# Reload of x, the opening's turn of maxima and a turn of the second norm, in other places

## The chip, the cores and the metric

The kernel runs on all 8 cores of one Trainium2 chip. Each core has two of the 16 batch elements and all the weights, and the cores exchange nothing. The time is that of one execution in microseconds on the device, up to the end of the slowest core. A core has TensorE (matrix products and transposes, into PSUM), VectorE, ScalarE, GpSimd and SyncE (SP, which issues every DMA here).

## The reference

A transformer layer with adaptive norms, on x of 16 x 512 x 512 floats, 16 heads of width 32, and a feed-forward width of 2048:

```python
xn = modulate(layernorm(x, ln1_w, ln1_b), cond @ wt_attn + bt_attn)
q, k, v = (xn @ wq + bq), (xn @ wk + bk), (xn @ wv + bv)      # split into 16 heads of 32
attn = softmax(q @ k.T / sqrt(32))
x = x + (merge_heads(attn @ v) @ wo + bo)
xn = modulate(layernorm(x, ln2_w, ln2_b), cond @ wt_ffn + bt_ffn)
out = x + (gelu(xn @ w1 + b1) @ w2 + b2)
```

## The kernel before

Every product with weights, and the scores, are taken in three passes over a high and a low part of each operand (`HI`, `LO`), which ScalarE (high) and VectorE or GpSimd (low) split off. The work is one long program, written by hand in order for each engine, with semaphores between them. The order comes from tables of slots: three passes `b` = -1, 0, 1 of 64 slots `tau`. In pass `b` the probabilities of element `b` are computed, while the projections, the scores for the maxima and the norms of the next element (or of the one before) are put between them. Pass -1 is the opening: it has only projections and first scores of element 0. The feed-forward part follows, 32 steps, with its weights coming in by a ring of eight raw buffers.

The steps that the change and its surroundings touch:

- **Scores for the maxima** (`s_ready`, L588): two matmuls of 512 columns per even slot, in `s_pair`, and in the opening in turn with `st_pair`. VectorE reduces each half to a negated maximum (L1009, `max_done`). In the opening a score waits for the reduction three numbers back, elsewhere for the one just before.
- **Turn of maxima** (`turn_maxima`, L550): after eight reductions (a head pair) TensorE transposes the 8 columns of maxima into bank `TR`; ScalarE copies them to `rows` (L798, `neg_copied`), and SP writes them as row 97 of the stacked operands (L1268, `neg_landed`). The probability scores (L571) carry the maxima as that row, and the first of a head pair waits for it. The table `TURNS` holds these turns ("neg"), those of the first norm ("x") and of the second ("f"). In the opening there is one, in slot 56.
- **Loads behind that row on SP** in the opening: half of wt_ffn (L1232, 2 x 512 KB, slot 57), then the stack loads of heads 5 to 7 (L1279, three DMAs of 128 KB for each head).
- **Third key unit of element 0** (L467, unit "k", 0, 2): ScalarE adds its bias and rounds it to `staging` (L744), for which the loads of heads 4 to 7 must have landed; VectorE makes the low part (L964, `qk_lo`). Both free bank `G` for the next unit of v (L477).
- **Probabilities**: L571 into `st_pair`, exponentials on ScalarE (L822, and L818 for both halves at once from step 58 on), sums over pairs of key tiles on GpSimd (`add_pair`, L1173), sums over keys on TensorE in bank `SUM` (`add_keys`, L518), products with v in bank `U` (L503). VectorE transposes bank `SUM` (L973, `sums_turned`), takes reciprocals and normalises.
- **Reload of x** for the residual of element 0: SP, pass 1, slot 2 (L1262, 1 MB, `resid_landed`). GpSimd adds the bias bo to its four tiles (`residual_bias`, L1160), in slots 7, 13, 17 and 21 of `RESID_AT`. The attention output is added later (L944).
- **Turns of the second norm** of element 0: pass 1, slots 42, 43, 45 and 47 (L611, four transposes each). `f_bank` gives the bank: `G` for the first, `TR` for the other three. ScalarE applies the modulation (L782, `ft_copied`) and rounds (L790), VectorE makes the low part (L938). A turn in `TR` waits until the use of `TR` before it is read.
- **First weights of the feed-forward part**: `FW_SPLIT_AT` says in which slot ScalarE rounds them (L723); piece 2 is w1 of step 1, in slot 48. The up-projections of steps 0 and 1 (L537) already run in slots 46 to 61.

Of the kernel before, what the change touches and what calls it, by code (L numbers as in the profile page):

```python
# [47 lines left out]
def conditioned_layer(nc, x, condT_in, vecs, wq, wk, wv, wo, bo, wt_attn, wt_ffn, w1, w2, b2, out):  # L48
# [117 lines left out]
    with ExitStack() as whole:  # L166
# [116 lines left out]


        FW_LOAD_AT = {27: 0, 40: 2, 41: 1, 43: 3, 50: 4, 51: 5, 53: 6, 57: 7, 61: 8, 62: 9}
        FW_SPLIT_AT = {37: 0, 48: 2, 54: 1, 58: 3, 60: 4}
        FIRST_ORDER = [0, 2, 1, 3, 4, 5]
        UP_AT = {46: (0, [0]), 48: (0, [1]), 50: (0, [2]), 52: (0, [3]),
                 53: (1, [0]), 56: (1, [1]), 60: (1, [2]), 61: (1, [3])}
# [17 lines left out]


        MOMENTS_AT, ROWS_AT = 0, {3: 0, 4: 1, 6: 2, 7: 3}
        RESID_AT = {7: 0, 13: 1, 17: 2, 21: 3}  # L310

        NORM2_AT = {34: 0, 38: 1}
        SWITCH = 58


        def f_bank(f):
            return TR if f else G

        def st_banks(m):

# [114 lines left out]
        with nc.Block() as block:  # L435
            @block.tensor
            def _(pe):
# [69 lines left out]
                def add_keys(g, part):  # L507

                    for hp in (2 * g, 2 * g + 1):
                        added(pe, hp, part)  # L510
                    if part == 0:
                        wait(pe, sums_turned, g)
                    if g == 0 and part == 0:
                        wait(pe, v_copied, 2)
                    for y in range(2):
                        for e in range(2):
                            q = 2 * y + e
                            last = pe.matmul(SUM[HD * q:HD * (q + 1), :], ones_quad[:],  # L518
                                             (y_sums[:, e, :] if y else x_sums[:, part, e, :]),
                                             start=(part == 0), stop=(part == 1))  # L520
                    last.then_inc(sums_done, 1)
# [31 lines left out]
                def one_pass(b, live):  # L553
                    if b == 0:
                        pe.wait_ge(ones_done, 2)
                    for tau in range(64):
# [18 lines left out]
                            if 2 * m in SUMS_AT:  # L575
                                add_keys(*SUMS_AT[2 * m])
                        for when, kind, rel, n in TURNS:
                            if kind == "neg" and when == tau and when % 2 == 0 and rel in live:
                                turn_maxima(b + rel, n, 64 * b + when)
                        rel, h = (t + 4) // NH, (t + 4) % NH  # L580
                        if rel in live and tau % 2 == 0:
# [12 lines left out]
                        for i, (when, kind, rel, n) in enumerate(TURNS):  # L594
                            if when != tau or rel not in live or (kind == "x" and b == -1):
                                continue
                            if kind == "neg":
                                if when % 2:
                                    turn_maxima(b + rel, n, 64 * b + when)
                            else:  # L600
                                rows_done, rows_of, turned = ((z_done, xz, x_turned) if kind == "x"
                                                              else (fz_done, zrows[b + rel], f_turned))
                                wait(pe, rows_done, TT * (b + rel + 1))
                                bank = f_bank(n) if kind == "f" else TR
                                if bank is TR:
                                    wait(pe, *turn_bank_freed(64 * b + when))
                                    wait(pe, mod_summed, 4)
                                else:
                                    wait(pe, v_copied, 4 * NB)
                                for q in range(TT):  # L610
                                    last = pe.transpose(bank[:, q * P:(q + 1) * P], rows_of[:, q, n * P:(n + 1) * P], ident[:])  # L611
                                last.then_inc(turned, 1)
# [616 lines left out]
            def _(sp):  # L1229
# [24 lines left out]
                def one_pass(b, live):  # L1254
                    for tau in range(64):
                        t, s = tau // SUB, tau % SUB
                        if b == -1 and tau == 36:
                            wait(sp, x_turned, KD)
                            sp.dma_start(xz[:], x_v[1]).then_inc(x_landed, DMA)
                        if b == NB - 1 and tau == 2:  # L1260
                            wait(sp, x_turned, KD * NB)
                            sp.dma_start(xz[:], x_v[0]).then_inc(resid_landed, DMA)  # L1262
                        for when, kind, rel, n in TURNS:
# [114 lines left out]
```

## Time and profile before

| | us |
|---|---|
| median of 3 runs | 440.08 (439.67 to 440.5) |
| profiled execution, its time | 441.12 |
| profiled execution, span of the slowest core | 439.6 |
| spans of all cores | 435.7 to 439.6 |
| TensorE busy on the slowest core | 418.4 |
| VectorE, ScalarE, GpSimd busy | 247.8, 189.8, 140.4 |

The profile is of one execution, on core 1 unless another is named; all its times count from that core's first instruction. A busy TensorE is not one at its peak. An engine that waits costs time only if it is on the chain of work that ends last, so the rows further down are read for what ended a wait ("<-") and for how long it was.

### The profile page before, as it was taken

Reading aid. Unit: us, or ns where it says so; the run is one execution under the profiler, and the core shown is the slowest. Engines: PE = TensorE matmul, PEld = TensorE weight load, DVE = VectorE, ACT = ScalarE, POOL = GpSimd, SP = SyncE. Lnnn points to the kernel's source line nnn. Section 1 sums busy time; section 2 is a strip of 40 time slices with the busy share of each in tenths; the row PEclk is TensorE's granted clock in tenths of the full one; section 3 lists DMA queues with packets and bytes.
Section 4 is the critical chain, followed back from the end, with each engine's and each line's share of the span. In section 5 each row is a group of like instructions: output and inputs, shape, how many; then the busy total and the mean of one; then the engine's idle time right before and its main releaser. Section 6 shows DMA issues by size and latency. Waiting matters only on the chain.

```text
span 439.6 us, 7452 instructions; the slowest of 8 cores (435.7 to 439.6 us)
## 1 busy us (share of the span) xinstructions
PE 418.4 (95%) x2098; PEld 295.2 (67%) x2098; DVE 247.8 (56%) x404; ACT 189.8 (43%) x325; POOL 140.4 (32%) x121
## 2 busy tenths in 40 slices
PE   5988999999999989999979999999999999999997
PEld 5766865654565646656734468888888888888885
DVE  3468646568465736556683595445444875554423
ACT  1262336666465534543377954212154533333310
POOL 4036058544334345642854420400512111110000
PEclk9899999999999989999999999999999999999999
DMA  6967875405133450513322436311213453331002
GB/s 177 300 196 168 202 178 137 82 6 121 24 74 74 106 135 14 127 30 75 73 73 64 154 105 201 101 49 54 91 48 98 143 192 97 95 98 48 0 1 95
DMA packets 23351, 45.15 MB, mean 103 GB/s; under 512 B 3472, under 2 KB 3600, under 8 KB 23312
## 3 DMA queue, kind: packets, MB, share of 16 engines
q1 hardware_dynamic: 23312, 44.68, 36.9%
q8 instruction: 19, 0.31, 0.3%
q14 instruction: 20, 0.16, 0.1%
HBM read 29.92 MB, written 2.10 MB: 73 GB/s over the span
## 4 chain that ended last, share of the span: by engine, by line
PE 84%; DVE 4%; DMA 4%; issue 4%; ACT 2%; POOL 2%; SPq 0%; ACTq 0%; DVEq 0%; POOLq 0%
PE ps L537 19%; PE st_pair L665 10%; PE s_pair L665 10%; PE ps L467 8%; PE s_pair L588 7%; PE ps L503 7%; PE st_pair L571 6%; PE ps L420 5%; PE ps L477 5%; PE ps L518 3%; DMA stack<-rows 2%; DMA xz<-x_part 1%; DVE neg_max L1009 1%; POOL y_sums L1173 1%; PE ps L442 1%
## 5 line engine op out<-in xcount | busy, mean ns | idle before, releaser
L1009 DVE TENSOR_REDUCE neg_max<-s_pair 128x1 f32<-128x512 f32 x120 | 77.2, 685 | 60.4 <-PE s_pair L588 59.8
L822 ACT ACTIVATE probs<-st_pair 128x512 f32<-128x512 f32 x116 | 62.8, 594 | 52.9 <-PE st_pair L571 52.3
L1173 POOL TENSOR_TENSOR x_sums<-probs 128x512 f32<-128x512 f32 x32 | 41.5, 1316 | 96.6 <-ACT probs L822 88.6
L872 ACT ACTIVATE hid_full<-ps,vec 128x512 f32<-128x512 f32 x32 | 21.9, 684 | 67.3 <-PE ps L537 62.9
L665 PE MATMUL st_pair<-w_ring,hid 128*128 128x512 f32 x192 | 48.9, 390 | 0.0
L1092 DVE CAST hid<-hid_full 128x512 fp32r<-128x512 f32 x32 | 13.9, 434 | 61.9 <-PE s_pair L665 60.7
L665 PE MATMUL s_pair<-w_ring,hid 128*128 128x512 f32 x192 | 48.8, 389 | 0.0
L537 PE MATMUL ps<-xnT,w_ring 128*128 128x512 f32 x192 | 47.9, 395 | 0.0
L537 PE MATMUL ps<-attnT,w_ring 128*128 128x512 f32 x192 | 46.1, 389 | 0.0
L1173 POOL TENSOR_TENSOR y_sums<-probs 128x512 f32<-128x512 f32 x32 | 41.6, 1321 | 10.4 <-ACT probs L822 7.4
L588 PE MATMUL s_pair<-stack 96*128 96x512 f32 x120 | 43.0, 437 | 1.0 <-DVE neg_max L1009 0.7
L571 PE MATMUL st_pair<-stack 97*128 97x512 f32 x122 | 41.3, 416 | 2.5 <-DMA stack<-rows 2.2
L537 PEld LDWEIGHTS ps<-xnT,w_ring 128*128 128x128 f32 x192 | 35.4, 188 | 10.5 <-issue 3.4
L665 PEld LDWEIGHTS st_pair<-w_ring,hid 128*128 128x128 f32 x192 | 36.0, 188 | 8.3 <-issue 0.8
L588 PEld LDWEIGHTS s_pair<-stack 96*128 96x128 f32 x120 | 19.6, 190 | 32.1 <-issue 30.1
L665 PEld LDWEIGHTS s_pair<-w_ring,hid 128*128 128x128 f32 x192 | 36.0, 188 | 7.5
L537 PEld LDWEIGHTS ps<-attnT,w_ring 128*128 128x128 f32 x192 | 36.0, 188 | 7.5
L503 PE MATMUL ps<-probs,v_op 128*32 128x512 f32 x256 | 35.8, 603 | 1.9 <-ACT heads_raw L758 1.1
L571 PEld LDWEIGHTS st_pair<-stack 97*128 97x128 f32 x122 | 21.0, 192 | 9.8 <-issue 6.4
L1094 DVE TENSOR_TENSOR hid<-hid_full,hid 128x512 fp32r<-128x512 f32 x32 | 23.4, 733 | 3.3
L718 ACT ACTIVATE w_ring<-raw_high 128x512 fp32r<-128x512 f32 x30 | 18.5, 625 | 15.8 <-PE s_pair L665 15.8
L718 ACT ACTIVATE w_ring<-raw 128x512 fp32r<-128x512 f32 x28 | 17.1, 625 | 15.5 <-PE s_pair L665 15.5
(155 smaller groups left out, 569.9 us busy)
## 6 DMA issues: line engine op xcount, KB each, us to landing
stack<-staging SPq DMA_DIRECT2D x84, 128.0 KB, 2.3
raw_high<-w SPq DMA_DIRECT2D x32, 256.0 KB, 2.7
raw<-w SPq DMA_DIRECT2D x31, 256.0 KB, 2.7
wt_raw_attn<-wt_attn SPq DMA_DIRECT2D x4, 512.0 KB, 11.1
xz<-x_part SPq DMA_DIRECT2D x2, 1024.0 KB, 11.6
wt_raw_ffn<-wt_ffn SPq DMA_DIRECT2D x4, 512.0 KB, 7.3
stack<-staging_second SPq DMA_DIRECT2D x12, 128.0 KB, 5.0
xz<-x_part SPq DMA_DIRECT2D x2, 512.0 KB, 7.2
```

Of the source, the lines that this page charges most:

```text
L420: last = pe.matmul(bank[:], r(attnT[:, a, g, n * P:(n + 1) * P]), r(w_o[:, c, g, :]), start=(m == 0), stop=(m == 11))
L467: last = pe.matmul(bank[:], r(w_at[kind][:, a, part, n * P:(n + 1) * P]), r(lnT[bb][:, c, part, :]), start=(part == 0 and j == 0), stop=(p ...
L503: last = pe.matmul(U[HD * q:HD * (q + 1), :], v_op[:, kt, (2 * hp + e) % NH, :], probs[:, 2 * (m % PRING) + e, :], start=(kt == 0), stop=( ...
L537: last = pe.matmul(HB[i % 2][:], r(w1_ring[:, i % FRING, a, k, :]), r(fnT[b][:, d, k, :]), start=(k == 0 and j == 0), stop=(k == KD - 1 an ...
L571: pe.matmul(st_banks(m)[0][e][:], r(stack[0:97, 1, h, kt * P:(kt + 1) * P]), r(stack[0:97, 0, h, :]), start=True, stop=True).then_inc(st_r ...
L588: pe.matmul(s_banks(b + rel, pair)[0][e][:], r(stack[0:96, 0, h % RING, (s + e) * P:(s + e + 1) * P]), r(stack[0:96, 1, h % RING, :]), sta ...
L665: last = pe.matmul(ACC[q][:], r(hid[:, 2 * (i % 2) + a, q * P:(q + 1) * P]), r(w2_ring[:, i % FRING, d, :]), start=(c == 0 and j == 0), st ...
L718: act.activation(r(hi), words, ACT.Copy).then_inc(fw_hi, 1)
L822: act.activation(probs[:, 2 * (m % PRING) + e, :], ST[e][:], ACT.Exp, scale=SCALE).then_inc(full_done, 1)
L1009: dve.tensor_reduce(neg_max[:, h // 2 % 2, h % 2, s + e:s + e + 1], s_banks(bb, (SUB * h + s) // 2)[1][:, e, :], AX.X, ALU.max, negate=Tru ...
L1094: dve.tensor_tensor(r(hid[:, 2 * (i % 2) + LO, :]), hid_full[:, i % 2, :], hid[:, 2 * (i % 2) + HI, :], ALU.subtract).then_inc(hid_lo, 1)
L1173: pool.tensor_tensor(y_sums[:, e, :] if y else x_sums[:, part, e, :], probs[:, 2 * (first % PRING) + e, :], probs[:, 2 * (second % PRING) ...
```

## The change

It leaves every computation and every size as they are. Five things move:

1. In the opening the turn of maxima comes behind the scores of its slot and the part of v that follows them, no longer ahead of them.
2. SP issues the reload of x in slot 5 of pass 1, behind the row of maxima and the stack loads of heads 6 and 7, no longer in slot 2.
3. GpSimd adds bo to it in slots 12, 14, 18 and 22.
4. The third turn of the second norm goes to bank `SUM`. It waits for VectorE's transpose of the sums of group 5 (`sums_turned`), and the key sums of group 6 wait until ScalarE has read the turn (`ft_copied`). The fourth turn, in `TR`, now waits for the reading of the second.
5. ScalarE rounds piece 2 of the feed-forward weights in slot 50 instead of 48, and VectorE splits it one slot behind.

```diff
-        FW_SPLIT_AT = {37: 0, 48: 2, 54: 1, 58: 3, 60: 4}
+        FW_SPLIT_AT = {37: 0, 50: 2, 54: 1, 58: 3, 60: 4}
...
-        RESID_AT = {7: 0, 13: 1, 17: 2, 21: 3}
+        RESID_AT = {12: 0, 14: 1, 18: 2, 22: 3}
...
         def f_bank(f):
-            return TR if f else G
+            return (G, TR, SUM, TR)[f]
...
                     if part == 0:
                         wait(pe, sums_turned, g)
+                        if g == 2 * NG - 2:
+                            wait(pe, ft_copied, 3)
...
                         for when, kind, rel, n in TURNS:
-                            if kind == "neg" and when == tau and when % 2 == 0 and rel in live:
+                            if kind == "neg" and b >= 0 and when == tau and when % 2 == 0 and rel in live:
                                 turn_maxima(b + rel, n, 64 * b + when)
...
                             if kind == "neg":
-                                if when % 2:
+                                if when % 2 or b < 0:
                                     turn_maxima(b + rel, n, 64 * b + when)
...
                                 if bank is TR:
                                     wait(pe, *turn_bank_freed(64 * b + when))
                                     wait(pe, mod_summed, 4)
+                                elif bank is SUM:
+                                    wait(pe, sums_turned, 2 * NG - 2)
                                 else:
                                     wait(pe, v_copied, 4 * NB)
...
-                        if b == NB - 1 and tau == 2:
+                        if b == NB - 1 and tau == 5:
                             wait(sp, x_turned, KD * NB)
                             sp.dma_start(xz[:], x_v[0]).then_inc(resid_landed, DMA)
```

TensorE in the opening, before (the turn is the row with `neg_max`):

```order
L588 MATMUL s_pair<-stack 128x512 [waits max_done] x2
L477 MATMUL ps<-w_v,attnT 128x256 x6
L550 MATMUL ps<-ident,neg_max 8x128 [waits max_done]
L588 MATMUL st_pair<-stack 128x512 [waits stack_landed2,max_done]
L588 MATMUL st_pair<-stack 128x512 [waits max_done]
L477 MATMUL ps<-w_v,attnT 128x256 x6
L588 MATMUL s_pair<-stack 128x512 [waits max_done] x2
```

And now, with the line numbers of the changed kernel:

```order
L590 MATMUL s_pair<-stack 128x512 [waits max_done] x2
L477 MATMUL ps<-w_v,attnT 128x256 x6
L590 MATMUL st_pair<-stack 128x512 [waits stack_landed2,max_done]
L590 MATMUL st_pair<-stack 128x512 [waits max_done]
L477 MATMUL ps<-w_v,attnT 128x256 x6
L552 MATMUL ps<-ident,neg_max 8x128 [waits max_done]
L590 MATMUL s_pair<-stack 128x512 [waits max_done] x2
```

The turn moved behind one score pair and six matmuls of v; the score pair in `s_pair` still follows it.

SP at the start of pass 1, before:

```order
L1262 DMA xz<-x_part 128x4x512 [waits x_turned]
L1268 DMA stack<-rows 1x8x128 [waits neg_copied]
L1279 DMA stack<-staging 32x2x512 [waits qk_lo,st_ready]
L1279 DMA stack<-staging 32x2x512 x2
L1279 DMA stack<-staging 32x2x512 [waits qk_lo,st_ready]
L1279 DMA stack<-staging 32x2x512 x2
L1268 DMA stack<-rows 1x8x128 [waits neg_copied]
```

And now:

```order
L1272 DMA stack<-rows 1x8x128 [waits neg_copied]
L1283 DMA stack<-staging 32x2x512 [waits qk_lo,st_ready]
L1283 DMA stack<-staging 32x2x512 x2
L1283 DMA stack<-staging 32x2x512 [waits qk_lo,st_ready]
L1283 DMA stack<-staging 32x2x512 x2
L1266 DMA xz<-x_part 128x4x512 [waits x_turned]
L1272 DMA stack<-rows 1x8x128 [waits neg_copied]
```

The reload stands between the first and the second row of maxima in both, but behind the first row and its six stack loads now.

TensorE at the third and fourth turn of the second norm (`zrows_first`), before:

```order
L611 MATMUL ps<-ident,zrows_first 128x128 [waits fz_done,ft_copied,mod_summed]
L611 MATMUL ps<-ident,zrows_first 128x128 x3
L571 MATMUL st_pair<-stack 128x512 [waits full_done] x2
L503 MATMUL ps<-probs,v_op 32x512 [waits full_done]
L503 MATMUL ps<-probs,v_op 32x512 x3
L588 MATMUL s_pair<-stack 128x512 [waits max_done] x2
L537 MATMUL ps<-xnT,w_ring 128x512 [waits ft_copied,fw_lo_first,fn_lo]
L537 MATMUL ps<-xnT,w_ring 128x512 x2
L611 MATMUL ps<-ident,zrows_first 128x128 [waits fz_done,ft_copied,mod_summed]
L611 MATMUL ps<-ident,zrows_first 128x128 x3
L571 MATMUL st_pair<-stack 128x512 [waits full_done] x2
L518 MATMUL ps<-x_sums,ones_quad 32x512 [waits x_added,y_added,sums_turned]
```

And now:

```order
L615 MATMUL ps<-ident,zrows_first 128x128 [waits fz_done,sums_turned]
L615 MATMUL ps<-ident,zrows_first 128x128 x3
L573 MATMUL st_pair<-stack 128x512 [waits full_done] x2
L503 MATMUL ps<-probs,v_op 32x512 [waits full_done]
L503 MATMUL ps<-probs,v_op 32x512 x3
L590 MATMUL s_pair<-stack 128x512 [waits max_done] x2
L539 MATMUL ps<-xnT,w_ring 128x512 [waits ft_copied,fw_lo_first,fn_lo]
L539 MATMUL ps<-xnT,w_ring 128x512 x2
L615 MATMUL ps<-ident,zrows_first 128x128 [waits fz_done,ft_copied,mod_summed]
L615 MATMUL ps<-ident,zrows_first 128x128 x3
L573 MATMUL st_pair<-stack 128x512 [waits full_done] x2
L520 MATMUL ps<-x_sums,ones_quad 32x512 [waits x_added,y_added,sums_turned,ft_copied]
```

Nothing changed its place; the first turn shown no longer waits for `ft_copied`, and the key sums at the end do.

## Rows read from the trace of the kernel before

**Rows 1.** The page: shares of the chain of work that ended last, by engine.
```profile
PE 84%; DVE 4%; DMA 4%; issue 4%; ACT 2%; POOL 2%; SPq 0%; ACTq 0%; DVEq 0%; POOLq 0%
```

**Rows 2.** Spans and mean granted clock of the cores.
```profile
core 0: 437.3 us, clock 0.996
core 1: 439.6 us, clock 0.992
core 2: 437.0 us, clock 1.000
```

**Rows 3.** Timeline, core 1, opening: start us, us, engine, what [idle before<-releaser].
```profile
42.33 1.28 DVE L1009 TENSOR_REDUCE neg_max<-s_pair 128x1 f32<-128x512 f32 x2
43.76 0.27 PE L550 MATMUL ps<-ident,neg_max 128*8 128x128 f32 x1 [1.22 <-DVE neg_max L1009]
44.46 0.77 SPq L1268 DMA_DIRECT2D stack<-rows  x1
```

**Rows 4.** Timeline, core 2, first pass, the third key unit.
```profile
59.57 0.69 ACT L744 ACTIVATE staging<-ps,vec 128x512 fp32r<-128x512 f32 x1 [3.46 <-DMA stack<-staging_second]
61.36 0.95 PE L477 MATMUL ps<-w_v,attnT 128*128 128x256 f32 x6 [0.23 <-DVE staging L964]
```

**Rows 5.** Timeline, core 1, the same place.
```profile
57.22 0.69 ACT L744 ACTIVATE staging<-ps,vec 128x512 fp32r<-128x512 f32 x1 [2.14 <-DMA stack<-staging_second]
59.95 0.88 PE L477 MATMUL ps<-w_v,attnT 128*128 128x256 f32 x6
```

**Rows 6.** Timeline, core 1, the reload and the row of maxima.
```profile
150.42 0.52 SPq L1262 DMA_DIRECT2D xz<-x_part  x1
153.35 0.69 SPq L1268 DMA_DIRECT2D stack<-rows  x1
154.20 3.93 SPq L1279 DMA_DIRECT2D stack<-staging  x6
160.84 0.70 PE L571 MATMUL st_pair<-stack 97*128 97x512 f32 x2 [2.17 <-DMA stack<-rows]
```

**Rows 7.** Reload on cores 1 and 5: KB, us to landing.
```profile
xz<-x_part SPq DMA_DIRECT2D x1, 1024.0 KB, 9.9
...
xz<-x_part SPq DMA_DIRECT2D x1, 1024.0 KB, 5.4
```

**Rows 8.** Stretch of core 1: us, busy time by engine, PEclk, DMA share, GB/s.
```profile
161.60:166.20 4.60, 4.60 (x22) 1.43 (x18) 1.95 (x3) 2.83 (x5) 0.23 (x1) 0.63 0.03 9
```

**Rows 9.** Timeline, core 0, undisturbed, after the reload.
```profile
163.02 0.70 SPq L1268 DMA_DIRECT2D stack<-rows  x1
168.74 0.63 PE L571 MATMUL st_pair<-stack 97*128 97x512 f32 x2
169.00 1.31 POOL L1160 TENSOR_TENSOR xz<-xz,bo_b 128x512 f32<-128x512 f32 x1
176.05 2.53 POOL L1173 TENSOR_TENSOR x_sums<-probs 128x512 f32<-128x512 f32 x2 [5.74 <-ACT probs L822]
```

**Rows 10.** Timeline, core 1, turns of the second norm.
```profile
226.94 1.06 ACT L822 ACTIVATE probs<-st_pair 128x512 f32<-128x512 f32 x2
227.89 0.78 ACT L782 ACTIVATE f_second<-ps,mod 128x512 f32<-128x512 f32 x1
228.92 0.63 PE L611 MATMUL ps<-ident,zrows_first 128*128 128x128 f32 x4 [2.10 <-ACT f_second L782]
229.30 0.71 PE L571 MATMUL st_pair<-stack 97*128 97x512 f32 x2
230.04 1.08 ACT L822 ACTIVATE probs<-st_pair 128x512 f32<-128x512 f32 x2 [0.65 <-PE st_pair L571]
```

**Rows 11.** Busy time in stretches, core 0, behind its third turn.
```profile
226.00:229.90 3.90, 3.90 (x15) 1.85 (x15) 2.14 (x5) 2.38 (x4) 0.00 (x0) 0.56 0.00 0
```

**Rows 12.** Timeline, core 1, the rounding of w1 and the tail of attention.
```profile
236.18 0.61 ACT L723 ACTIVATE w_ring<-raw 128x512 fp32r<-128x512 f32 x1
241.11 1.02 ACT L818 ACTIVATE probs<-st_pair 128x1024 f32<-128x1024 f32 x1 [0.82 <-POOL y_sums L1173]
```


## The prediction

> **What bounds the kernel now.** I read the page's chain of work first: TensorE holds 84% of it, DMA, VectorE and plain issue time 4% each [rows 1]. The kernel is a TensorE stream with a few holes, so an edit is worth what it takes out of a hole of TensorE, and only on the core that ends last. Next come the cores: core 1 ends at 439.6 us, core 0 at 437.3 and core 2 at 437.0, the other five below these [rows 2]. The profiled execution took 441.12 us, 1.5 more than core 1's span and 1.04 more than the median of 440.08. An edit that frees core 1 alone pays 439.6 - 437.3 = 2.3 us and no more. The four holes that the change touches are these, in order of time.
>
> In the opening TensorE stands 1.22 us ahead of the first turn of maxima, since VectorE ends the last of the eight reductions at 43.6 us [rows 3]. At the start of batch element 1, on core 1 alone, it stands 2.17 us for the row of negated maxima: the row was issued at 153.35 us, behind the reload of x (issued at 150.42, landed 9.9 us later), and arrived just before 160.84 [rows 6, 7]. In the 4.6 us that follow, the granted clock is 0.63 of full speed, a mix of 2.4 and 1.2 GHz [rows 8]. In the second norm TensorE stands 2.10 us ahead of the third turn, as ScalarE reads bank TR (the second turn) until 228.67 us [rows 10]. On core 0 the same wait is followed by 3.9 us at a clock of 0.56 [rows 11]; on core 2 it isn't, its mean clock is 1.000 [rows 2].
>
> **The turn behind the scores.** Moved: one transpose, behind two score matmuls and six matmuls of v. Those two scores need only reductions 5 and 6, which end before 42.33 us, so they and the v part run inside the hole; the turn then issues when it did, at about 43.76, for they fill the 1.22 us nearly to the brim. The row that leaves on SP at 44.46 [rows 3], and the load of wt_ffn and nine stack loads queued behind it, keep their times. Behind the turn, the next score pair starts about 1.2 us sooner. So far the gain is 1.2 us on every core.
>
> What is late next? ScalarE's evacuation of the third key unit (L744) waits for the landing of just those stack loads, and VectorE's low part (L964) follows it. TensorE's next v part (L477) needs the bank that the two free. On core 2 L744 starts at 59.57, and L477 at 61.36, 1.79 us later, already waiting 0.23 [rows 4]. The landings don't move, so core 2 gains **nothing**: the wait moves from 43 to 60 us. On core 1 L744 starts at 57.22 and L477 at 59.95 [rows 5]; it could start at 57.22 + 1.79 = 59.01, a gain of 0.9. The bounds for any core are 0 and 1.2 us; I take each core's own value.
>
> **The reload of x.** SP issues it behind the row and six stack loads instead of ahead of them. The 2.17 us of core 1 go, and so does the slow clock: 4.6 us x (1 - 0.63) = 1.7 us. Together 3.9 us, on core 1 only. Now x is ahead of the *next* row. On core 0 that row is issued at 163.02, and its first user runs at 168.74 [rows 9]. The reload will be issued near 158.1, when the six issues that began at 154.20 are through [rows 6]; with the 5.4 to 9.9 us measured [rows 7] it lands between 163.5 and 168.0. That is ahead of 168.74, by 0.7 us at worst. Cost 0, and up to a stall if x is slower still.
>
> GpSimd adds the bias to x behind four more additions of probabilities. Its first bias is now at the place of the second one, 169.00 on core 0, and the two stand together until 171.6; the next addition comes at 176.05, for which it waited 5.74 us anyway [rows 9]. Cost 0: the cover that is left is 4.4 us.
>
> The Trainium skill speaks against this part: "DMA: Bandwidth & Descriptors", section Queues, rings and completion order, says that on each DMA engine descriptors are consumed in ring order, so a row issued behind 1 MB waits for it whichever row it is. The trace agrees for the first row; for the second, by that rule a landing of x past 168.74 would be a stall, and rival D has its time.
>
> **The third turn in the bank of sums.** The bank was read by VectorE's transpose of the group before, ahead of 226 us, so the turn can run right behind the score pair, at about 226.8 instead of 228.92. The 2.10 us are not all gained, because the next probability scores need a buffer of ScalarE: its two exponentials started at 226.94 and take 1.06 together, so the second score matmul can't start before about 228.1. It started half-way through the pair of 229.30, at 229.65 [rows 10]. The gain is 1.5 us on TensorE. On ScalarE the next exponentials start once it is through with the second turn, at 230.04 - 0.65 = 229.4 instead of 230.04; from the pair after that they follow TensorE, with 1.5. One wait is new: the key sums of group 6 wait for ScalarE's reading of the third turn, and the up-projection, the last turn of maxima and the scores are queued behind them. That reading stands behind the exponentials and comes only 0.65 us sooner, while the sums come 1.5 sooner; by the spacing of the rows I estimate that about half a microsecond of cover is left. Cost 0, and up to 0.9 if there is none. Bounds of this part: 0 (ScalarE takes it all back) and 2.1 us; I take **1.5**.
>
> On cores where the wait is followed by a slow clock, that goes too. On core 0: 3.9 x (1 - 0.56) = 1.7 us [rows 11].
>
> **Rounding w1 later.** It took 0.61 us at 236.18, ahead of a pair of exponentials [rows 12]. They get it back, so GpSimd starts its sums sooner. That had held up the exponential of 241.11 by 0.82 us; with TensorE 1.5 us ahead it would be the next limit, and with this edit it isn't. By the new times the rounding ends about when it did (1.5 sooner, then behind exponentials of 1.1), and its user, the second up-projection, still comes later; I estimate over half a microsecond of cover. Alone worth 0 to 0.6; here it protects the 1.5. From there to the end everything hangs on TensorE's progress, and the gain is carried through.
>
> **The sum, by cores.** Core 1: 439.6 - 0.9 - 3.9 - 1.5 = 433.3. Core 0: opening about 0.5, then 437.3 - 0.5 - 1.5 - 1.7 = 433.6. Core 2: 437.0 - 0 - 1.5 = **435.5**, and it becomes the last. With the 1.5 around the span: 437.0 us, or 4.1 less than the profiled execution. The ordinary runs lie 1.04 below that one. If only their core 1 was quicker, the change gives 437.0; if all their cores were, 436.0. I take the middle, **436.5**, 0.8% under the median.
>
> **Rivals.**
> A, the opening pays in full: the landings prove loose, or come sooner on the last core. Core 2 gives 437.0 - 1.2 - 1.5 = 434.3, time 434.8 to 435.8. Against it: core 2 already waits 0.23 us for that landing.
> B, the slow clock stays on the core that ends last: the new wait near 60 us on core 2 is 1.2 + 0.2 = 1.4 us, or a rest of the second norm's is followed by it. Core 2 ends at 435.5 + 1.7, time 438.2 to 438.7. For it: three rows of slow or full clock behind equal waits of 2.1 us on different cores, so it isn't decided by the wait alone [rows 2, 11]. Against: 1.22 us in the opening leave no trace in core 2's clock.
> C, the second norm gives nothing, as ScalarE and GpSimd bound the tail: 437.0 + 1.5 = 438.5, less the half microsecond of the median: 438.0.
> D, slower: the reload holds up the second row. It decides from a landing later than 10.6 us behind its issue. To lose more than everything gained it must take about 15: stall 4.4 us and 1.7 of slow clock behind it on a core like core 2, 435.5 + 6.1 + 1.5 = 443.1. No core's reload took more than 9.9 us. The section of the Trainium skill's "DMA: Bandwidth & Descriptors" named above has this order as its rule.
> E, the change doesn't do what it says: the slowest core is late from the first loads on and the holes hardly matter to it, time 439.5 to 440.5.
>
> **How the numbers follow.** Forecast 0.58 (435.8 to 437.6), A 0.10, B 0.14, C 0.07, D 0.05, E 0.06. A measurement here can tell about 0.2% from no change, that is 439.2 to 441.0. Faster: forecast, A, B and C, 0.89. Same: E, 0.06. Slower: D, 0.05. The range takes in A's lower and B's upper end: 434.9 to 438.8, which leaves out about 0.15.
>
> **What would show it.** Right: the turn of maxima issues at the same time as before with no wait named ahead of it, but the v part near 60 us waits over 1 us for VectorE's low part on cores whose L744 waits longest; no core waits for a row of maxima near 160 us; the third turn runs some 2 us sooner against the second, and the scores behind it wait for the exponentials; GpSimd's two biases stand together. Wrong: an L744 that starts sooner than before against the row's issue (A); a stretch with a clock under 0.9 behind 60 or 225 us on the last core (B); sums or exponentials that start at the old distance from the end of the second norm (C); a row of maxima named as the releaser near 168 us (D).

## The result, and the profile after

The changed kernel takes 438.88 us (median of 20 runs, 436.87 to 441.27) beside 440.12 for the kernel before (20 runs, 439.02 to 441.95): a ratio of 0.9967, interval 0.9954 to 0.9981. It is faster, by 1.2 us where 3.6 were forecast; 438.88 lies just above the upper end of the range, 438.8. Executions in which the cores of one die show a lower clock and the time is 457 us or more are left out of every number here. The profiled execution took 438.54 us, 1.5 more than its slowest core.

The cores first, as in [rows 2], from the view of spans and clocks of the changed kernel:

```profile
core 0: 434.1 us, clock 0.996
core 2: 436.6 us, clock 0.995
core 5: 437.0 us, clock 0.996
core 7: 435.9 us, clock 0.996
```

Cores 0, 1, 3 and 4 end at 433.5 to 434.6, close to what the prediction gave core 0 and core 1 (433.6, 433.3). Three cores (2, 5 and 7) end 1.3 us or more later than these, and one of them sets the time. Over all 20 runs the mean of all cores' spans is 434.7 us and the mean of the last core's 437.3, a distance of 2.6; of the kernel before, as timed beside the first experiments, the two are 436.3 and 438.4 (17 runs), a distance of 2.1. So the change takes 1.6 us from a core on average, and 1.1 from the last one.

The page's chain of work, which answers to [rows 1]:

```profile
PE 80%; DMA 5%; issue 3%; ACT 3%; DVE 3%; SPq 3%; POOL 2%; ACTq 0%; DVEq 0%; POOLq 0%
```

TensorE's part went down from 84% to 80%, SP's queue now has 3% and DMA 5%: the chain of the last core runs through transfers. Where, the timeline of the changed kernel's core 5 shows (start us, us, engine, what, idle before and releaser):

```profile
43.68 0.27 PE L552 MATMUL ps<-ident,neg_max 128*8 128x128 f32 x1
45.27 1.98 SPq L1236 DMA_DIRECT2D wt_raw_ffn<-wt_ffn  x2
47.34 5.85 SPq L1283 DMA_DIRECT2D stack<-staging_second  x9
55.18 1.24 PE L442 MATMUL ps<-wt_raw_ffn,cond_quad 128*32 128x512 f32 x8
59.29 0.69 ACT L748 ACTIVATE staging<-ps,vec 128x512 fp32r<-128x512 f32 x1 [5.56 <-DMA stack<-staging_second]
61.08 1.41 PE L477 MATMUL ps<-w_v,attnT 128*128 128x256 f32 x6 [2.15 <-DVE staging L968]
155.08 0.28 PE L552 MATMUL ps<-ident,neg_max 128*8 128x128 f32 x1
```

The turn of maxima issues with nothing named ahead of it, where [rows 3] had 1.22 us. But the v part waits 2.15 us at 61.08, and behind it the engine is slow: the six matmuls take 1.41 us instead of 0.88 in [rows 5]. The busy time in the stretch behind it (us, PE, PEld, DVE, ACT, POOL busy, PEclk, DMA share, GB/s):

```profile
61.30:64.70 3.40, 3.40 (x14) 2.36 (x15) 1.49 (x7) 0.92 (x3) 0.00 (x0) 0.51 0.88 218
```

From 61.30 to 64.70 the granted clock is 0.51, which is 1.2 GHz in place of 2.4: at most half of 3.4 us is lost, 1.7. Not all of it arrives: from the v part to the tenth turn of maxima this core needs 155.08 - 61.08 = 94.00 us, and core 2, which runs the same stretch at full clock, 154.51 - 61.83 = 92.68, so 1.3 us is what it cost. From the first turn of maxima to the tenth this core needs 155.08 - 43.68 = 111.40 us. In the kernel before this distance is 108.8 to 109.3 on every core, so on the core that ends last the opening's move did not give 0 to 1.2 us, it cost some 2.5.

Core 2 lost its time to the landing (timeline):

```profile
55.57 2.25 PE L442 MATMUL ps<-wt_raw_ffn,cond_quad 128*32 128x512 f32 x8
60.04 0.69 ACT L748 ACTIVATE staging<-ps,vec 128x512 fp32r<-128x512 f32 x1 [5.92 <-DMA stack<-staging_second]
61.83 0.94 PE L477 MATMUL ps<-w_v,attnT 128*128 128x256 f32 x6 [1.51 <-DVE staging L968]
```

The wait of 1.51 us at 61.83 is the expected one, and the v part starts 1.79 us behind ScalarE's 60.04, as the prediction has it. A second wait is hidden within a row: the eight matmuls of the condition with wt_ffn take 2.25 us, on core 5 1.24, on the others 1.06 or 1.07. The second half of that load had not landed when the fifth of them was due. The kernel before has 1.06 or 1.07 there on every core. This second wait costs core 2 nothing on top: without it TensorE would reach the v part 1.2 us sooner and stand there 1.2 us longer, for 61.83 is set by the landing.

The rest went as foreseen. The reload on core 0 (timeline, for [rows 6] and [rows 9]):

```profile
152.82 0.70 SPq L1272 DMA_DIRECT2D stack<-rows  x1
157.65 0.53 SPq L1266 DMA_DIRECT2D xz<-x_part  x1
157.97 0.63 PE L573 MATMUL st_pair<-stack 97*128 97x512 f32 x2
162.43 0.69 SPq L1272 DMA_DIRECT2D stack<-rows  x1
168.15 0.63 PE L573 MATMUL st_pair<-stack 97*128 97x512 f32 x2
168.43 2.54 POOL L1164 TENSOR_TENSOR xz<-xz,bo_b 128x512 f32<-128x512 f32 x2
```

The reload is issued behind the first row, and neither the first user (157.97) nor the one of the second row (168.15) waits. The two biases stand together on GpSimd. And the second norm, on core 0:

```profile
220.32 1.04 PE L615 MATMUL ps<-ident,zrows_first 128*128 128x128 f32 x8
222.13 0.60 PE L615 MATMUL ps<-ident,zrows_first 128*128 128x128 f32 x4
226.31 0.60 PE L615 MATMUL ps<-ident,zrows_first 128*128 128x128 f32 x4
231.64 0.63 ACT L727 ACTIVATE w_ring<-raw 128x512 fp32r<-128x512 f32 x1
232.38 1.42 DVE L929 TENSOR_TENSOR w_ring<-raw,w_ring 128x512 fp32r<-128x512 f32 x1 [0.63 <-ACT w_ring L727]
232.97 1.91 PE L539 MATMUL ps<-xnT,w_ring 128*128 128x512 f32 x6
251.10 0.60 PE L520 MATMUL ps<-y_sums,ones_quad 128*32 128x512 f32 x2
```

The first of these rows holds two turns, the second is the third turn, and no wait stands ahead of it; on no core is a low clock behind it. From the first row to the last turn it is 226.31 - 220.32 = 5.99 us. Core 5 of the kernel before, at full clock, needed 7.36:

```profile
220.84 1.04 PE L611 MATMUL ps<-ident,zrows_first 128*128 128x128 f32 x8
224.93 0.63 PE L611 MATMUL ps<-ident,zrows_first 128*128 128x128 f32 x4 [2.13 <-ACT f_second L782]
228.20 0.60 PE L611 MATMUL ps<-ident,zrows_first 128*128 128x128 f32 x4
252.67 0.60 PE L518 MATMUL ps<-y_sums,ones_quad 128*32 128x512 f32 x2
```

That is 1.37 us gained. From the last turn to the last key sums it is 251.10 - 226.31 = 24.79 now and was 252.67 - 228.20 = 24.47: 0.32 is given back. The row at 232.97 shows where: six matmuls of the up-projection of step 1 take 1.91 us and 1.55 where they wait for nothing. They stand for VectorE's split of w1 (232.38, 1.42 us in place of 0.69), which comes behind ScalarE's later rounding.

### The profile page after: what moved, and what is told of

The parts are those of the page before. It is cut to its first block, busy times and chain, and to the rows that moved or that the text cites. A ratio compares the mean times of both kernels' runs of the same rounds, so it can differ in the third digit from the quotient of the medians.

```text
span 437.0 us, 7452 instructions; the slowest of 8 cores (432.1 to 437.0 us)
## 1 busy us (share of the span) xinstructions
PE 419.7 (96%) x2098; PEld 295.6 (68%) x2098; DVE 247.9 (57%) x404; ACT 189.6 (43%) x325; POOL 140.8 (32%) x121
## 4 chain that ended last, share of the span: by engine, by line
PE 80%; DMA 5%; issue 3%; ACT 3%; DVE 3%; SPq 3%; POOL 2%; ACTq 0%; DVEq 0%; POOLq 0%
PE ps L539 19%; PE st_pair L669 10%; PE s_pair L669 10%; PE ps L467 7%; PE s_pair L590 7%; PE ps L503 7%; PE st_pair L573 6%; PE ps L420 5%; PE ps L477 5%; DMA wt_raw_attn<-wt_attn 3%; PE ps L520 3%; DMA stack<-staging_second 2%; SPq L1283 1%; POOL y_sums L1177 1%; SPq L1236 1%
```

## The experiments

Theory: the new wait near 60 us, with the slow clock that can follow it, eats the opening's gain on the core that ends last; the reload and the bank of the third turn do what they were meant to. Rivals: the opening pays, and another part pays less than foreseen; or these eight cores had bad luck with their loads. All kernels are timed against the kernel before on the same chip; the median and the number of runs are of what the ratio compares.

| kernel | us, median | runs | ratio to before | interval |
|---|---|---|---|---|
| the change | 438.88 | 20 | 0.9967 | 0.9954 to 0.9981 |
| the change without the opening's move | 436.72 | 5 | 0.9921 | 0.9906 to 0.9936 |
| before + opening's move alone | 440.67 | 10 | 1.0017 | 0.9999 to 1.0035 |
| before + reload alone | 439.41 | 11 | 0.9992 | 0.9974 to 1.001 |
| before + bank of the third turn alone | 436.89 | 6 | 0.993 | 0.9907 to 0.9953 |
| before, third key unit without its wait | 439.42 | 12 | 0.9997 | 0.9977 to 1.0017 |
| the change, the same wait out | 434.98 | 4 | 0.9887 | 0.9871 to 0.9903 |
| the change, w1 rounded in slot 48 | 438.21 | 9 | 0.9946 | 0.9922 to 0.9971 |
| the change, both edits | 435.18 | 6 | 0.9897 | 0.9875 to 0.9919 |
| both edits, turn ahead of the scores | 435.99 | 6 | 0.9916 | 0.9896 to 0.9935 |
| both edits, condition one slot later | 435.92 | 6 | 0.9918 | 0.9895 to 0.9942 |
| the change, half of the load of wt_ffn | 435.0 | 4 | 0.989 | 0.9874 to 0.9907 |

**The change without the opening's move.** The turn of maxima of the opening stands ahead of the scores again.

```diff
-                            if kind == "neg" and b >= 0 and when == tau and when % 2 == 0 and rel in live:
+                            if kind == "neg" and when == tau and when % 2 == 0 and rel in live:
...
-                                if when % 2 or b < 0:
+                                if when % 2:
```

> The changed kernel with the turn of maxima of the opening back ahead of the scores; the other four moves stay. Theory 1 (the opening's gain turns into a wait for the third key unit near 60 us, on late cores with a slow clock behind it, and there is nothing left on the core that ends last): the median is that of the changed kernel or up to 1 us below it, 437.9 to 438.9, no core shows over 0.3 us of wait ahead of the v part (L477) near 60 us, and from the first turn of maxima to the tenth it takes 108.8 to 109.3 us on every core, as before. Rival (the opening pays its 1.2 us on the last core, and it is the other parts that pay less than forecast): 1.2 us slower than the changed kernel, near 440.1.

Measured 436.72 us, 2.2 below the change and below what my own theory gave it. Its core 5, timeline:

```profile
42.30 0.27 PE L552 MATMUL ps<-ident,neg_max 128*8 128x128 f32 x1 [1.21 <-DVE neg_max L1013]
56.50 0.69 ACT L748 ACTIVATE staging<-ps,vec 128x512 fp32r<-128x512 f32 x1 [2.85 <-DMA stack<-staging_second]
58.51 0.88 PE L477 MATMUL ps<-w_v,attnT 128*128 128x256 f32 x6
151.20 0.28 PE L552 MATMUL ps<-ident,neg_max 128*8 128x128 f32 x1
```

The 1.21 us are back at 42.30, ScalarE waits 2.85 us for the landing, and TensorE does not wait at 58.51. First to tenth turn: 108.90 us, and 108.8 to 108.9 on six others. Core 3, the last of this execution, missed what I expected: it needs 109.96 us, and its v part waits for a late landing too:

```profile
61.78 0.95 PE L477 MATMUL ps<-w_v,attnT 128*128 128x256 f32 x6 [0.90 <-DVE staging L968]
```

So the wait near 60 us isn't made by the move alone; the move makes it longer and puts it on more cores. Over its runs the mean core ends at 434.2, the last at 435.3: the spread has shrunk from 2.6 to 1.2 us. In the changed kernel the opening's move costs 2.2 us by the medians, 2.0 by the ratios, whose intervals don't touch.

**The opening's move alone**, on the kernel before (the same lines, the other way).

> The kernel before with the move of the opening's turn alone. Theory 1: no faster than before, 440.1 to 441, with 0.6 to 2.2 us of wait ahead of L477 near 60 us on most cores and a stretch of slow clock behind the longest. Rival: 1.2 us faster, near 438.9.

Measured 440.67 us; the interval of the ratio, 0.9999 to 1.0035, just takes in no change, so alone it gains nothing and may cost 0.7 us. Two of its cores have nearly the same wait. Core 6, the v part and the stretch behind it:

```profile
61.17 0.95 PE L477 MATMUL ps<-w_v,attnT 128*128 128x256 f32 x6 [1.92 <-DVE staging L964]
```

```profile
62.50:65.90 3.40, 3.40 (x11) 0.65 (x9) 0.77 (x5) 1.66 (x3) 0.00 (x0) 0.50 1.00 347
```

Core 5, the same two views:

```profile
61.43 0.95 PE L477 MATMUL ps<-w_v,attnT 128*128 128x256 f32 x6 [2.13 <-DVE staging L964]
```

```profile
62.50:65.90 3.40, 3.20 (x16) 1.30 (x15) 0.77 (x5) 1.66 (x3) 0.00 (x0) 1.00 0.99 245
```

1.92 us are followed by a clock of 0.50, 2.13 us by 1.00. The wait alone does not decide it.

**No wait of the third key unit.** ScalarE's evacuation (L748) waited for the loads of heads 4 to 7, which read `staging_second`; it writes `staging`, so it can do without.

```diff
-                                if (bb, n) != (0, 1):
+                                if (bb, n) not in ((0, 1), (0, 2)):
                                     wait(act, stack_landed[(n + 1) % 2 * HG + j], 3 * DMA * (2 * bb + (n + 1) // 2))
```

> The changed kernel, but ScalarE's evacuation of the third key unit waits for the loads of heads 0 to 3 alone: those of heads 4 to 7 read another buffer (staging_second), so that wait guards nothing here. Theory 1: the wait ahead of L477 near 60 us goes on every core, the first to the tenth turn of maxima take 107.6 us instead of 107.7 to 111.4, no slow clock there, and the median falls by 1 to 2.5 us, to 436.5 to 438. Rival (the opening pays as it is): within 0.5 us of the changed kernel's 438.9.

Measured 434.98 us, better than expected. First to tenth turn is 107.5 us on six cores, so the opening's 1.3 us arrive in full there. Core 2, one of the other two, timeline:

```profile
43.74 0.27 PE L552 MATMUL ps<-ident,neg_max 128*8 128x128 f32 x1
54.28 0.69 ACT L748 ACTIVATE staging<-ps,vec 128x512 fp32r<-128x512 f32 x1 [0.48 <-PE ps L467]
55.25 1.95 PE L442 MATMUL ps<-wt_raw_ffn,cond_quad 128*32 128x512 f32 x8
59.55 0.88 PE L477 MATMUL ps<-w_v,attnT 128*128 128x256 f32 x6
152.13 0.28 PE L552 MATMUL ps<-ident,neg_max 128*8 128x128 f32 x1
```

ScalarE starts as soon as the product is ready, the v part waits for nothing, and what is left of the loss (108.39 us here) is the condition's product, 1.95 us for 1.06.

**The same wait out of the kernel before.**

> The kernel before with one edit: ScalarE's evacuation of the third key unit no longer waits for the loads of heads 4 to 7. In the kernel before this wait was covered (TensorE's v part behind it waited 0.23 us on one core), so by my account taking it away gives nothing there: within 0.5 us of before, ratio 0.999 to 1.0005. It is the opening's move that makes it cost something. Rival (the wait holds the kernel up wherever the turn stands): 1 us or more faster, since the changed kernel gained 3.9 us by the same edit.

Measured 439.42 us, ratio 0.9997 (0.9977 to 1.0017): within the noise it is worth nothing where the turn stands ahead of the scores, and 3.9 us in the changed kernel. It was covered, and the opening's move took its cover. This run's core 6 also shows what the third turn in `TR` costs, the stretch behind its wait of 2.13 us, with a granted clock of 0.50:

```profile
225.30:228.70 3.40, 3.40 (x14) 1.14 (x13) 1.29 (x2) 2.12 (x5) 0.00 (x0) 0.50 0.00 0
```

**What sets the landing.** The changed kernel with half of its first load of wt_ffn: 512 KB instead of 1 MB stand ahead of the nine stack loads. The condition's product reads the first part twice, so the output is wrong from there on.

```diff
-                            load_condition(1, wt_ffn, WT_LOAD_AT[b, tau])
+                            if WT_LOAD_AT[b, tau]:
+                                sp.dma_start(wt_raw[1][1][:, 0:2], wt_ffn[1, :, 0:2]).then_inc(wt_landed[1][1][0], DMA)
+                            else:
+                                load_condition(1, wt_ffn, 0)
```

> The changed kernel, but the first of the two loads of wt_ffn moves 512 KB instead of 1 MB (the second part is left out, and the condition's product reads the first part twice, so the output is wrong from there on). It tells what sets the landing of the loads of heads 4 to 7 that stand behind it on the queue. If it is what the queue has to move (my account: 12 loads of 128 KB and 1 MB ahead of them at some 240 GB/s), these land about 2 us sooner, ScalarE's evacuation of the third key unit waits less on every core, no v part near 60 us waits over 1 us, and the time is 435 to 436. Rival (it is the issuing of the nine loads, 7 us on the queue's own engine): landings and waits near 60 us stay, time 438 to 439.

Measured 435.0 us. The timeline of its core 3, the one with the latest landing (line numbers are one higher):

```profile
43.35 0.27 PE L553 MATMUL ps<-ident,neg_max 128*8 128x128 f32 x1
45.46 6.00 SPq L1284 DMA_DIRECT2D stack<-staging_second  x9
54.86 1.07 PE L442 MATMUL ps<-wt_raw_ffn,cond_quad 128*32 128x512 f32 x8
54.93 0.69 ACT L749 ACTIVATE staging<-ps,vec 128x512 fp32r<-128x512 f32 x1 [1.52 <-DMA stack<-staging_second]
58.27 0.88 PE L478 MATMUL ps<-w_v,attnT 128*128 128x256 f32 x6
```

From the turn to ScalarE's evacuation it is 11.6 us here and 10.7 to 11.2 on the five other cores where it waits for the landing, 11.0 on average; in the changed kernel 13.2 to 16.0, on average of eight cores 14.5. By its own landing event the last of the nine loads comes 10.8 us behind the turn on the average of all eight cores, and 14.4 in the changed kernel: 3.5 us sooner, where I had put 2. That refutes the rival as I wrote it, that the landings stay. But the edit does two things at once. Issuing the nine loads takes as long as before (6.00 us, on core 5 of the changed kernel 5.85), yet it begins 45.46 - 43.35 = 2.1 us behind the turn and not 47.34 - 43.68 = 3.7, as SP is through with the load of wt_ffn sooner; on average of the cores the last of the nine is issued 1.4 us sooner. How much of the 3.5 us is due to fewer bytes ahead and how much to the earlier issue isn't separated: the bytes alone could be as little as 2.1. The Trainium skill, "DMA: Bandwidth & Descriptors", section Queues, rings and completion order, has descriptors consumed in ring order on each engine; the trace agrees in so far as loads with 512 KB less ahead of them land sooner. Whole loads don't land in the order of issue, though: on core 5 of the changed kernel the first of the nine landed 9.9 us behind the turn, the second half of wt_ffn, issued ahead of it, 11.6 us.

**The reload alone**, on the kernel before.

```diff
-            RESID_AT = {7: 0, 13: 1, 17: 2, 21: 3}
+            RESID_AT = {12: 0, 14: 1, 18: 2, 22: 3}
...
-                        if b == NB - 1 and tau == 2:
+                        if b == NB - 1 and tau == 5:
```

> The kernel before with the reload of x and its bias moved alone. My account: nothing but the wait for a row of maxima near 160 us (2.17 us and 1.7 us of slow clock on the cores that have it) goes. Which core has it changes from run to run, so a median moves little: 438.7 to 439.8, ratio 0.997 to 0.9995. Rival (row held up one place later): a row of maxima as the releaser near 168 us and 440.5 or more. Rival (the reload was the largest part): 436.5 to 437.5.

Measured 439.41 us, ratio 0.9992 (0.9974 to 1.001): not told from no change, and no core waits near 160 or 168 us.

**The bank of the third turn alone**, on the kernel before, w1 rounded in slot 48 as before.

```diff
-            return TR if f else G
+            return (G, TR, SUM, TR)[f]
...
+                        if g == 2 * NG - 2:
+                            wait(pe, ft_copied, 3)
...
+                                elif bank is SUM:
+                                    wait(pe, sums_turned, 2 * NG - 2)
```

> The kernel before with the third turn of the second norm in the bank of sums alone, w1 rounded in slot 48. The profiled traces say 1.4 us from the first turn to the last one and from there 25.0 us to the last key sums, with the slow clock of 1.7 us gone where it was: 438.2 to 438.9, ratio 0.9955 to 0.9975. Rival (the bank change is what keeps the slow clock away, so it is worth more on the last core): 437.2 or less. Rival (it gives nothing, the tail hangs on ScalarE): 440.

Measured 436.89 us, under the 437.2 of the rival: this one edit is worth 2.6 us by the medians and 3.1 by the ratio, nearly the whole of what the change could give. Its order gives 1.4 us on every core. The rest goes with the clock: behind the wait of 1.8 to 2.1 us ahead of the third turn, 21 of the 32 cores profiled with that turn in `TR` had a stretch at 1.2 GHz, 3 of 8 in the kernel before, 7 of 8 in the one without the third key unit's wait. With the turn in `SUM` no core of any profile has it. At some 1.5 us for a stretch, 21 of 32 cores make 1.0 us for the mean core; with the 1.4 that is 2.4, and over the runs the mean core went from 436.2 to 433.8 us. Core 1 of this run also has the old place of the reload, with a wait of its own (timeline):

```profile
150.55 0.51 SPq L1266 DMA_DIRECT2D xz<-x_part  x1
153.48 0.69 SPq L1272 DMA_DIRECT2D stack<-rows  x1
159.76 0.70 PE L573 MATMUL st_pair<-stack 97*128 97x512 f32 x2 [0.97 <-DMA stack<-rows]
```

x took 8.7 us to land, so this is the wait of [rows 6], less than half as long; core 7 has one of 0.81. In the four profiles with the reload in slot 2 three cores of 32 wait there for over 0.4 us (2.17, 0.97 and 0.81 us), in those with slot 5 none, neither there nor at the next row.

**w1 rounded in slot 48.** One number of the table: `50: 2` back to `48: 2`.

> The changed kernel with w1's piece 2 rounded in slot 48 again. The trace of the changed kernel has the two halves of the up-projections at slots 52 and 53 take 1.91 us instead of 1.54, which I put down to the second one's wait for the split of piece 2. If so, from the fourth turn of the second norm to the end of the last key sums it takes 25.0 us again instead of 25.4, or more if the exponentials that stand behind the rounding are now the limit; the time differs by less than 0.4 us. If the piece isn't the cause, 25.4 stays.

Measured 438.21 us. Its core 5, the three rows that were late in the changed kernel:

```profile
230.28 0.62 ACT L727 ACTIVATE w_ring<-raw 128x512 fp32r<-128x512 f32 x1
231.69 0.68 DVE L929 TENSOR_TENSOR w_ring<-raw,w_ring 128x512 fp32r<-128x512 f32 x1
232.98 1.55 PE L539 MATMUL ps<-xnT,w_ring 128*128 128x512 f32 x6
```

The six matmuls take 1.55 us again, and from the last turn to the last sums it is 24.44 us, as in the kernel before. The 0.35 us are shown in the rows. Of the 0.7 us between the medians I ascribe no more than that to the edit: the intervals of the two ratios overlap, and only one of the eight profiled cores had a wait over 1 us near 60 us, where the change had three.

**Both edits.** The changed kernel with the wait out and w1 rounded in slot 48.

> The changed kernel with two edits of mine: ScalarE's evacuation of the third key unit no longer waits for the loads that read the other staging buffer, and w1 is rounded in slot 48 again. By itself the first gave 434.98 and the second saved 0.36 us between the last turn and the key sums: together 434.3 to 435.0, and the interval from last turn to sums 25.0 instead of 25.4. Rival (once the wait is gone GpSimd or the exponentials take the 0.36 back): 435.0 to 435.3.

Measured 435.18 us, 0.2 above the version with the first edit alone; with 6 and 4 runs the two medians aren't told apart. The time lies in the rival's range, but the rows speak for the edit, for the interval from last turn to sums is 24.4 to 24.5 us, that of the kernel before. Its first to tenth turn is 107.5 us on nearly all cores.

**Both edits, and the turn ahead of the scores again.**

> The kernel of e7_both with the turn of maxima of the opening ahead of the scores again, as in the kernel before. My account: with the wait near 60 us gone, the opening's move is worth its 1.2 us on every core, so this one is 1.0 to 1.5 us slower than e7_both, 435.5 to 436.4. Rival (taking the wait away is worth its time by itself, whatever the opening does): within 0.3 us of e7_both.

Measured 435.99 us, 0.8 above. The intervals of the two ratios overlap, but in the profiles it is 108.8 us from the first to the tenth turn on every core and 107.5 with the turn behind. The move is worth 1.3 us to a core once nothing behind it is late, and it shows in the last core as about 0.8.

**Both edits, and the condition one slot later** (`(0, 3): 1` to `(0, 4): 1`), to free the product that took 2.25 us.

> The kernel of e7_both with the product of the condition with the first half of wt_ffn one slot later. In the changed kernel the eight matmuls took 2.25 us on core 2 instead of 1.06, as they now come before the second half of that load has landed on some cores. Expected: all cores at 1.06 there, the distance from the first to the tenth turn of maxima 107.5 us on all of them, and 0 to 0.4 us below e7_both. Rival (ScalarE's copy of the product now comes late for the turn of the condition behind it): a new wait one slot later and 0.3 us or more above e7_both.

Measured 435.92 us, 0.7 above, which the two intervals don't tell apart: not better. From the first to the tenth turn it is 107.5 us on five cores and up to 108.57, on core 1. The product takes 1.06 or 1.07 us on every core, as expected. But TensorE arrives sooner at the next user of the same queue, core 1, timeline:

```profile
56.22 0.71 PE L590 MATMUL s_pair<-stack 96*128 96x512 f32 x2 [0.80 <-DMA stack<-staging_second]
```

The scores of the next head wait 0.80 us for their stack load, which stands behind wt_ffn too. This is neither of the two outcomes I had written down, but the same thing once more.

## Why the prediction was wrong

**The opening, and the step that failed.** "The landings don't move, so core 2 gains nothing: the wait moves from 43 to 60 us." The mechanism is the right one: the turn issues when it did, with no wait, the v part near 60 us waits for VectorE's low part, and ScalarE's evacuation waits for the stack loads. The step that failed is the floor of this term, "The bounds for any core are 0 and 1.2 us; I take each core's own value": it lets the move lose its gain and no more. Measured on the cores that end late, the term is below 0: -1.1 us on core 2 (110.44 us from the first to the tenth turn, 109.30 before), -2.5 on core 5, and -2.2 on the median. With it goes the chance of 0.14 for a slow clock behind the new wait (rival B), whose sign came on the last core. The loss has these parts:

- The landing isn't a property of a core. I took each core's own value from one execution. By ScalarE's start behind the turn it came after 13.5 us on core 1, 14.8 on core 2 and 14.3 on core 5 before, and after 14.0, 16.0 and 15.6 now. The 1.2 or 1.3 us by which cores 2 and 5 land later come on top of the gain that is lost, and on core 2 they are the whole of the 1.1 us.
- The wait was up to 2.15 us, and a low clock followed it on core 5: 1.3 us more. Against B I had said that 1.22 us in the opening leave no trace; but the wait doesn't stay 1.22, it is that plus a late landing.
- The load ahead on the queue has a user of its own, which I had not priced: the condition's product, late by 1.2 us on core 2. In the changed kernel the wait behind it is shorter by the same time, so it adds nothing; it counts only once that wait is out (0.9 us on core 2 there).

Taking the move out gives 436.72 us, nearly the number of the forecast, whose sum had the opening at 0 on the last core. The miss of 2.4 us is in the main the 2.2 us of this step, and the time is that of one core in eight: a loss that falls on a core by chance falls on the last core in most runs. In 13 of the 20 runs the last core is one with a mean clock under 0.9935, though only 20 of the 160 cores are. Without the opening's move it is 1 core of 40; but with the move and w1 in slot 48 it is 3 of 72, so how often the slow clock comes isn't settled by these counts.

**The reload.** Right in its mechanism, with no stall anywhere and the second row not held up (rival D did not come). Its 3.9 us on core 1 were that core's in that execution. At the kernel's level it is worth too little to tell (439.41).

**The third turn.** Sized at 1.5 us; the rows give 1.4 for the order alone and 1.0 with what the later rounding takes. The slow clock went as foreseen, but I counted it for core 0 and not for the last core, since in the one profile core 2 didn't have it. Of the 32 cores profiled with the turn in `TR` 21 have it, and alone the part gave 2.6 to 3.1 us. So this term was too small at the kernel's level, and the w1 term and the 3.9 us of the reload were too large; that the kernel without the opening's move comes out at 436.72, beside a forecast of 436.5, is in part luck.

**Rounding w1 later.** "Over half a microsecond of cover" was an estimate by spacing, and wrong: the up-projection waits 0.36 us for VectorE's split. I had followed ScalarE's instruction and not the one of VectorE that hangs on it.

**GpSimd's bias and the new wait of the key sums** cost nothing, as forecast: the two biases stand together (168.43) and no sum waits for the reading of the third turn.

**The sign** was right, at 0.89. Rival B's time, 438.2 to 438.7, is the nearest to what was measured, and its mechanism is part of what happened, on core 5 instead of core 2.

## What to carry to other kernels

A wait that is taken out ahead of a fixed transfer comes back at the transfer's first user, and at each further user of that queue. Look up the slack of all of them, not of the one with the longest wait, and ask whether the wait on them is needed at all: here one wait too many on ScalarE, free in the old order, cost 3.9 us in the new one, and without it the kernel takes 435.0 us, 1.1% less than before. Take the spread of landings over cores and executions as the term for the last core, never one core's own value: eight cores draw each time, and the slowest draw is the time. When work is moved later, follow it to the instruction that needs its result two engines on.

## What the runs showed that I had not expected

- Behind nearly equal waits of TensorE the clock can stay or fall. Of the 36 waits of 1.79 to 2.17 us in these profiles, behind the third turn, at 60 us and at 160 us, 24 were followed by a stretch at 1.2 GHz, which cost 1.2 to 1.8 us each; 1.92 us on one core were, 2.13 us on its neighbour in the same execution were not. The Trainium skill, "TensorE: Matmul & The Clock Gate", section The HAM clock gate, says that the window in which the gate watches the engine is free-running and isn't reset when a kernel starts; the rows agree in so far as the same code and nearly the same wait come out either way.
- 512 KB fewer ahead on a queue brought the loads behind them 3.5 us sooner. With 240 GB/s I had worked out 2; as the loads were issued 1.4 us sooner too, the rows give no bandwidth, and what else shared it wasn't tried.
- One and the same load landed 13.1 to 15.9 us after the turn that it stands behind, on eight cores of one execution. On cores 2 and 7, two of the three late ones, the DMA engines were busy for 0.00 and 0.03 of the time from 47 to 49 us, on the others for 0.69 to 0.87, although on core 2 the first part of wt_ffn had been issued at 45.66 us. They began late; why isn't shown, and core 5 was late without it.
